# The attention branch's normalised rows are scaled by POOL inside its norm step instead of by DVE in a step of its own

## Chip, cores and metric

The kernel runs on one core of one Trainium2 chip. The metric is device time in microseconds (us) of one execution, median of three runs. The engines are named as the profile names them: PE (TensorE, matmuls), DVE (VectorE), ACT (ScalarE), POOL (GpSimd) and SP (which here only issues DMAs).

## What is computed

Eight images of 64 channels by 64 by 64 go through three stages: a 3x3 involution, an attention branch with low-rank queries and keys and an MLP, and a feed-forward net whose expert is chosen by a route. The stage that matters here is the head of the attention branch, which normalises twice: the tower's own norm, and the branch's first norm of what comes out.

```python
h = _L0_tok_ref(x, ...)
h = h + _L0_attn_ref(_layernorm(h, axis=-1), ...)        # _layernorm: (x - m) / sqrt(v + eps)
h = h + _L0_ffn_ref(_layernorm(h, axis=-1), ...)
# in _L0_attn_ref
h = layernorm(x, ln1_g, ln1_b)                           # x is the tower's normed h
xm = h @ Wx + bx
q = softmax(xm @ Wq, axis=-1); k = softmax(xm @ Wk, axis=-2); v = xm @ Wv
fx = attn + x
```

The kernel keeps two arrays for this: `zn`, the rows scaled for the inner norm (what the logits and the pooling read), and `z`, the rows after the tower's norm alone (what the residual reads).

## The kernel before

An image lies as 128 partitions (two halves of 64 channels) by 2048 elements, that is 32 rows of 64 each. Most steps work on a quarter (`c`, 512 elements) or a half (`g`, 1024 elements) of it.

The five engines each run a queue of their own, in order. What stands in a queue is written out by hand in the table `SLOT_ORDER`: one **turn** of the table does a part of the work of four images, stage A (involution) of the newest image, B (attention) of the one before, M (MLP) and C (feed-forward) of the two before that; a plus or minus behind the letter takes one image earlier or later. Each engine picks from the table the steps that it has a function for. There are 11 turns, counted here from 0: in turns 0 to 2 the pipeline fills, turns 3 to 7 are full, turns 8 to 10 drain. Turns 3 to 6 are a hardware loop over pairs. Semaphores tie the queues to each other.

The steps around the change:

- `stats0` (DVE, L835 `BATCH_NORM_STATS2`) takes mean and variance of each row of the involution's result `h0`.
- `norm0` (POOL, L499 on) turns these into scales: a dozen instructions on 16 numbers a partition, two of them powers (L494 and L512), with the subtraction of the mean between them (L508, 128x1024). It stands in the table once a half: `A norm0 0` late in a turn, `A+ norm0 1` early in the next one. The last of its instructions (L514) raises `scale_ready`.
- `scale` (DVE, L844 to L847) waits for `scale_ready`, multiplies half an image of `zn` by row scales (L846) and raises `zn_ready`. `B- scale 0` stands at the end of a turn, between two `stats` steps; `B scale 1` stands in the next turn, between the filters (L829, `wide`) and the low halves of the MLP's activations (L941, `ge_lo`).
- `first_norm`, the step `z` (POOL, L521), waits for `zn_ready` and for `lo2`, and writes the half of `z`. `lo2` is raised by `split2` (DVE, L921), which has then read the last image's `z`.
- `zt` (PE, L1084; its result is taken out by ACT, L567) waits for `zn_ready` and transposes `zn`.
- Behind `norm0 0` POOL has `fx 0` (L525), then in the next turn `norm2 0`, `norm3 1`, `fx 1`, `norm2 1` (each ends with L530 or L535), `z 0`, `norm0 1`, `z 1`. ACT's `apply2` (L592) and `apply3` (L608) wait for norm2 and norm3.

A run of DVE's queue early in a full turn is: `y` (L813) twice, `xrun` (L825, a copy from SBUF to SBUF), `split2` (L921), `z3T` (L936), `ge_lo` (L941), `y`, `xrun`, `y`. PE's first filter matmul (L1049) waits for all four `y`.

Of the kernel before, what the change touches and what calls it, by code (L numbers as in the profile page):

```python
# [24 lines left out]
ALU = mybir.AluOpType  # L25
# [3 lines left out]
P = 128  # L29
IMAGES, CH, ROWS, W = 8, 64, 64, 64  # L30
# [44 lines left out]
def after(eng, sem, value):  # L75

    if not isinstance(value, int) or value > 0:
        eng.wait_ge(sem, value)


class Banks:
# [40 lines left out]
  B+ apply2 1, M ft 1, A conv 0, C z3t 2, A conv 1, B+ norm2 0, M w1 0 0, A regroup 0, B+ split2 1, C z3t 3,  # L122
  M w1 0 1, M low 0, M+ norm3 1, A conv 2, B logits 0, A regroup 1, A conv 3, C z3t 0, A prepare 0, M w1 0 2,
  B zt 1, M w1 0 3, M w2 0 0, A filters 0 0, M w1 1 0, A filters 1 0, M low 1, B logits 1, M w1 1 1, A filters 0 1,
  A filters 1 1, M w2 0 1, M ft 2, B+ fx 1, A filters 0 2, B scale 1, M w1 1 2, M w2 0 2, A patches 0, B+ norm2 1,
  M w1 1 3, M low 2, A filters 1 2, M ft 3, B z 0, M w2 0 3, B zt 2, A filters 0 3, M w1 2 0, A filters 1 3,
  M low 3, B zt 3, M w1 2 1, M stats3 0, B logits 2, M w2 1 0, B logits 3, A regroup 2, M w1 2 2, M w2 1 1, C wi 0,
  A regroup 3, A patches 1, A patches 2, M w2 1 2, A load, A patches 3, M low 4, B kmax, M w1 2 3, A+ norm0 1,
# [4 lines left out]
  M low 6, M w2 3 0, M low 7, B experts, M apply3 0, M w2 3 1, B attend 0, M w2 3 2, A involve 3, A prepare 3,  # L133
  B stats2 0, M w2 3 3, C e2 0, B fx 0, B attend 1, C e1 2, B qt 1, B stats2 1, C wi 4, C e2 1, M stats3 2,
  M stats3 3, C e1 3, C e2 2, C wi 5, M split3 0, B attend 2, C e1 4, C e2 3, B stats2 2, C e1 5, C e2 4, C wi 6,
  B attend 3, A stats0 2, B- scale 0, C wi 7, C e1 6, C e2 5, C e1 7, C e2 6, B stats2 3, A stats0 3, B- zt 0,
  C e2 7, B apply2 0, C out 0, C out 1, B split2 0, C out 2, M apply3 1, M- ft 0, M split3 1, C out 3, C- z3t 1
"""

# [7 lines left out]
def tower_kernel(nc, A, out):  # L147
    ctx = ExitStack()
    with ctx:
        def sb(name, shape, dt=F32):  # L150
            return ctx.enter_context(nc.sbuf_tensor(name, shape, dt))

        def sem(name):
            return ctx.enter_context(nc.semaphore(name))


        consts = sb("consts", [P, sum(w for _, w in CONSTANTS)])
        at = {}
        for name, w in CONSTANTS:
# [36 lines left out]
        zn = sb("zn", [P, COLS])  # L196
# [23 lines left out]
        st = {k: sb(f"st{k}", [P, 8, HR]) for k in (0, 2, 3)}  # L220
# [67 lines left out]
        z_ready, scale_ready, zn_ready = sem("z_ready"), sem("scale_ready"), sem("zn_ready")  # L288
# [24 lines left out]
        def before(im, n=1):  # L313
            return Image(im.i - n, None, None)

        def run(steps, images):

            for name, stage, *args in slot_order():
                if name in steps and stage in images:
                    steps[name](images[stage], *args)  # L320

        def slots(eng, steps, first={}, second={}):


            def peeled(s):
                return {k: Image(s - n, (s - n) // 2, (s - n) % 2) for k, n in LAG.items() if 0 <= s - n < IMAGES}

            last = max(LAG.values())
            for s in range(last):
                run({**steps, **({0: first, 1: second}.get(s, {}))}, peeled(s))  # L330
            pairs = (IMAGES - last) // 2
            with eng.Fori(0, pairs) as j:
                for d in range(2):
                    run(steps, {k: Image(2 * j + (last + d - n), j + (last + d - n) // 2, (last + d - n) % 2)
                                for k, n in LAG.items()})
            for s in range(last + 2 * pairs, IMAGES + last):
                run(steps, peeled(s))

        def tiles(ap):
            return ap.rearrange("p (t w) -> p t w", w=W)  # L340
# [117 lines left out]
        def _(pool):  # L458
# [38 lines left out]
            def half(ap, g):  # L497
                return tiles(ap)[:, HT * g:HT * g + HT, :]

            def spread(s, k):  # L500
                return s[:, k, :].unsqueeze(2).to_broadcast([P, HT, W])

            def norm0(im, g):
                after(pool, z_ready, 2 * (im.i - 1) + (g + 1))
                link, s = statistics(0, im, g)
                bank_b.full(pool, before(im), "pool")

                link(pool.tensor_tensor(half(zn[:, :], g), half(h0[im.p][:, :], g), spread(s, 0), ALU.subtract))  # L508
                link(pool.tensor_tensor(s[:, 4, :], s[:, 7, :], s[:, 7, :], ALU.mult))
                link(pool.tensor_tensor(s[:, 4, :], s[:, 4, :], s[:, 5, :], ALU.mult))  # L510
                link(pool.tensor_tensor(s[:, 4, :], s[:, 4, :], c_eps, ALU.add))
                link(pool.tensor_tensor(s[:, 6, :], s[:, 4, :], neg_half[:, 0:HT], ALU.pow))  # L512
                pool.tensor_tensor(s[:, 2, :], s[:, 4, :], s[:, 6, :], ALU.mult)
                pool.tensor_tensor(s[:, 1, :], s[:, 6, :], s[:, 7, :], ALU.mult).then_inc(scale_ready, 1)  # L514
                assert link_count[0] == (g + 1) * LN_STEPS[0]

            def first_norm(im, g):
# [15 lines left out]
            def norm3(im, g):  # L533
                link, s = statistics(3, im, g)
                pool.tensor_tensor(s[:, 1, :], s[:, 0, :], s[:, 7, :], ALU.mult).then_inc(n3_rows, 1)  # L535
                assert link_count[3] == (g + 1) * LN_STEPS[3]

            slots(pool, {"norm0": norm0, "z": first_norm, "norm2": norm2, "fx": fx, "norm3": norm3})


# [113 lines left out]
        def _(dve):  # L654
# [185 lines left out]
                after(dve, scale_ready, 2 * (im.i - 1) + (c // 2 + 1))  # L840
                stats(0, h0[im.p], c)

            def scale(im, g):
                dve.wait_ge(scale_ready, 2 * im.i + (g + 1))  # L844
                v = tiles(zn[:, :])[:, 16 * g:16 * g + 16, :]
                dve.tensor_tensor(v, v, st[0][:, 1, 16 * g:16 * g + 16].unsqueeze(2).to_broadcast([P, 16, W]),  # L846
                                  ALU.mult).then_inc(zn_ready, 1)  # L847

            def kmax(im):
                bank_b.taken(dve, im, "logits", CHUNKS - 1)  # L850
                dve.tensor_reduce(kmx[:, :], lg[:, :, HKR:2 * HKR].rearrange("p t k -> p k t"), AX.X,
                                  ALU.max).then_inc(k_step, 1)
# [105 lines left out]
            def add_ffn(im, c):  # L958
                b = bank_c.full(dve, im, "out", c)
                v = chunk(h1[im.p], c)  # L960
                dve.tensor_tensor(v, psum[:, b, :], v, ALU.add).then_inc(freed[b], 1)  # L961

            slots(dve, {"conv": conv, "regroup": regroup, "filters": filters, "stats0": stats0, "scale": scale,
                        "kmax": kmax, "stats2": stats2, "stats3": stats3, "low": low,
                        "kshift": kshift, "qmax": qmax, "qsum": qsum, "pool": pool, "mix": mix, "mixt": mixt, "attend": attend, "split2": split2,
                        "split3": split3, "ft": ft, "z3t": z3t, "w2": w2, "out": add_ffn},
                  first={"prepare": prepare}, second={"experts": experts})
# [290 lines left out]
```

## Time and profile before

| | |
|---|---|
| median of 3 runs | 839.08 us (838.82 to 841.34) |
| the profiled execution | 839.79 us, of it the span of instructions 837.9 us |
| PE busy | 688.8 us, 82% of the span |
| ACT busy | 620.5 us, 74% |
| DVE busy | 570.7 us, 68% |
| POOL busy | 414.7 us, 49% |

The times of runs are of the whole execution; rows of the trace count from the first instruction. Busy shares are means over turns in which different engines end the waits, so they say little about what one instruction is worth.

### The profile page before, as it was taken

To read this page: it belongs to the slowest core of one execution; us is meant where nothing else is said; L and a number is where in the kernel's file an instruction comes from. 1 tells how busy PE (TensorE), PEld (TensorE's weight loads), DVE (VectorE), ACT (ScalarE), POOL (GpSimd) and SP (SyncE) were. 2 spreads that over 40 slices of the span, in tenths; PEclk is the share of its full clock that TensorE was granted. 3 is DMA by queue.
4 is the path that set the end of the run, shared out by engine and by line. 5 is a ranking of instruction groups with operands and counts; after the bars stand their busy time and mean duration, and the time that the engine had idled before them with its cause. 6 is when DMAs were issued, how large, how long until landed. Compare 5 with 4: busy or idle time off the path is not lost.

```text
span 837.9 us, 18165 instructions
## 1 busy us (share of the span) xinstructions
PE 688.8 (82%) x6201; PEld 473.4 (56%) x6201; DVE 570.7 (68%) x1463; ACT 620.5 (74%) x1168; POOL 414.7 (49%) x666
## 2 busy tenths in 40 slices
PE   2866855984689979997899889996999879978987
PEld 0545742773377567755676567754774756554444
DVE  6756774997599639965797569856995488356121
ACT  1224208775978898988888898889788988899753
POOL 0083359259924982298327851796159713803100
PEclk9989676996799999999999999999999799969999
DMA  6250171005000520041104120312000300120132
GB/s 82 60 106 1 28 124 2 2 3 77 1 1 4 77 58 20 3 78 41 39 3 62 42 51 2 54 33 70 1 3 25 78 1 6 45 54 1 30 90 59
DMA packets 60849, 31.80 MB, mean 38 GB/s; under 512 B 42644, under 2 KB 55636, under 8 KB 60756
## 3 DMA queue, kind: packets, MB, share of 16 engines
q1 hardware_dynamic: 59280, 30.59, 19.1%
q8 instruction: 53, 0.87, 0.5%
q10 hardware_dynamic: 1476, 0.01, 0.2%
q14 instruction: 40, 0.33, 0.1%
HBM read 20.09 MB, written 10.50 MB: 37 GB/s over the span
## 4 chain that ended last, share of the span: by engine, by line
PE 37%; ACT 27%; DVE 21%; issue 10%; POOL 3%; DMA 1%; ACTq 1%; DVEq 0%; POOLq 0%
ACT z L592 9%; ACT normed L608 8%; PE psum L1197 7%; PE psum L1192 5%; PE psum L1049 3%; DVE bn L835 3%; PE psum L1057 2%; PE psum L1141 2%; ACT gelu L622 2%; DVE y L813 2%; PE psum L1091 2%; PE psum L1204 2%; PE psum L1178 2%; DVE xrun L825 2%; DVE kmx L885 2%
## 5 line engine op out<-in xcount | busy, mean ns | idle before, releaser
L494 POOL TENSOR_TENSOR st<-st,neg_half 128x16 f32<-128x16 f32 x48 | 139.9, 2915 | 3.8
L484 POOL TENSOR_TENSOR st<-bn 128x16 f32<-128x16 f32 x48 | 13.6, 282 | 214.3 <-DVE bn L835 214.3
L622 ACT ACTIVATE gelu<-psum,b_col 128x512 f32<-128x512 f32 x128 | 86.9, 682 | 14.3 <-PE psum L1165 13.7
L592 ACT ACTIVATE z<-z,st 128x64 f32<-128x64 f32 x256 | 86.4, 427 | 3.0 <-issue 1.7
L608 ACT ACTIVATE normed<-h,st 128x64 f32<-128x64 f32 x256 | 86.4, 428 | 0.4 <-POOL st L535 0.4
L941 DVE TENSOR_TENSOR ge_lo<-gelu,ge_hi 128x1024 f16<-128x1024 f32 x64 | 78.0, 1228 | 3.6 <-ACT ge_hi L627 3.3
L521 POOL TENSOR_TENSOR z<-zn,st 128x1024 f32<-128x1024 f32 x16 | 36.6, 2291 | 88.2 <-DVE zn L846 76.4
L1148 PE MATMUL psum<-ident,sp 128*128 128x128 f16 x512 | 46.3, 248 | 39.5 <-DVE sp L921 26.7
L961 DVE TENSOR_TENSOR h<-psum,h 128x512 f32<-128x512 f32 x32 | 22.0, 689 | 73.7 <-PE psum L1204 73.5
L627 ACT ACTIVATE ge_hi<-gelu 128x1024 f16<-128x1024 f32 x64 | 67.7, 1057 | 5.9
L1192 PE MATMUL psum<-hid_a,ew 128*128 128x512 f32 x128 | 69.9, 629 | 1.1 <-ACT wide L640 0.7
L1148 PEld LDWEIGHTS psum<-ident,sp 128*128 128x128 f16 x512 | 39.4, 115 | 54.5 <-issue 21.8
L1197 PE MATMUL psum<-hid_b,ew 128*128 128x512 f32 x128 | 69.9, 631 | 0.2 <-ACT hid_b L635 0.2
L835 DVE BATCH_NORM_STATS2 bn<-h 128x6 f32<-128x64 f32 x512 | 69.1, 215 | 0.0
L1204 PEld LDWEIGHTS psum<-fo_w,wide 128*128 128x128 f32 x512 | 66.2, 203 | 0.9
L1204 PE MATMUL psum<-fo_w,wide 128*128 128x64 f32 x512 | 65.1, 284 | 0.0
L557 ACT ACTIVATE xpatch<-psum 108x512 f32<-108x512 f32 x64 | 37.2, 597 | 35.2 <-PE psum L1057 34.5
L1178 PE MATMUL psum<-w_hi,ge_hi 128*128 128x64 f16 x512 | 58.8, 196 | 4.3 <-DVE ge_lo L941 4.3
L927 DVE TENSOR_TENSOR sp<-normed,sp 128x1024 f16<-128x1024 f32 x16 | 21.6, 1351 | 55.6 <-ACT sp L614 55.6
L1178 PE MATMUL psum<-w_lo,ge_hi 128*128 128x64 f16 x512 | 58.5, 195 | 0.0
L1178 PE MATMUL psum<-w_hi,ge_lo 128*128 128x64 f16 x512 | 58.5, 195 | 0.0
L1178 PEld LDWEIGHTS psum<-w_hi,ge_hi 128*128 128x128 f16 x512 | 48.0, 100 | 12.6 <-DVE ge_lo L941 7.2
(208 smaller groups left out, 1890.2 us busy)
## 6 DMA issues: line engine op xcount, KB each, us to landing
ew<-expert_w SPq DMA_DIRECT2D x64, 129.0 KB, 2.1
out<-h SPq DMA_DIRECT2D x64, 128.0 KB, 2.3
xpad<-in_x SPq DMA_DIRECT2D x8, 288.0 KB, 5.6
xpad<-in_x SPq DMA_DIRECT2D x8, 272.0 KB, 4.5
xpad<-in_x SPq DMA_DIRECT2D x8, 256.0 KB, 6.3
expert_w<-sp SPq DMA_DIRECT2D x2, 1024.0 KB, 11.5
xpad<-in_x SPq DMA_DIRECT2D x8, 240.0 KB, 6.5
consts<-in_constants SPq DMA_DIRECT2D x1, 230.0 KB
```

Of the source, the lines that this page charges most:

```text
L494: link(pool.tensor_tensor(s[:, 7, :], s[:, 6, :], neg_half[:, 0:HT], ALU.pow))
L592: ins = act.activation(u[:, t, :], v[:, t, :], ACT.Identity, scale=s[:, 7, t:t + 1], bias=s[:, 1, t:t + 1])
L608: ins = act.activation(u[:, t, :], v[:, t, :], ACT.Identity, scale=s[:, 7, t:t + 1], bias=s[:, 1, t:t + 1])
L622: act.activation(gelu[:, u % 2, f, :], psum[:, b, :], ACT.Gelu, bias=b1_col[:, f:f + 1]).then_inc(freed[b], 1)
L627: act.activation(ge_hi[:, u % 3, :, :], gelu[:, u % 2, :, :], ACT.Copy).then_inc(ge_high, 1)
L835: ins = dve.bn_stats(bn[kind][:, t, :], ap[:, W * t:W * t + W])
L941: dve.tensor_tensor(ge_lo[:, u % 3, :, :], gelu[:, u % 2, :, :], ge_hi[:, u % 3, :, :], ALU.subtract).then_inc(ge_low, 1)
L1148: mm = pe.transpose(o[:, P * k:P * k + P], src[:, TPC * c + k, :], ident16[:, :])
L1178: mm = pe.matmul(psum[:, b, W * t:W * t + W], g[:, u % 3, f, n:n + P], w[:, f, :], start=False, stop=(f == 1 and g is ge_lo), skip_group_c ...
L1192: pe.matmul(psum[:, b, :], ew[:, s % WE_RING, 0:HID], hid_a[:, s % 2, :], start=True, stop=True).then_inc(filled[b], 1)
L1197: pe.matmul(psum[:, b, :], ew[:, s % WE_RING, HID:2 * HID], hid_b[:, s % 2, :], start=True, stop=True).then_inc(filled[b], 1)
L1204: mm = pe.matmul(psum[:, b, W * k:W * k + W], hid_c[:, TPC * c + k, :, :].rearrange("p hh c -> p (hh c)"), fo_w[:, :], start=False, stop=T ...
```

## The change

`scale` leaves the table and DVE's queue. In POOL's `norm0` two lines are added: a wait for POOL's own last scale, and the same multiply, on POOL. `zn_ready` is now raised by POOL. Nothing else moves, and no DMA is touched.

```diff
-  A filters 1 1, M w2 0 1, M ft 2, B+ fx 1, A filters 0 2, B scale 1, M w1 1 2, M w2 0 2, A patches 0, B+ norm2 1,
+  A filters 1 1, M w2 0 1, M ft 2, B+ fx 1, A filters 0 2, M w1 1 2, M w2 0 2, A patches 0, B+ norm2 1,
...
-  B attend 3, A stats0 2, B- scale 0, C wi 7, C e1 6, C e2 5, C e1 7, C e2 6, B stats2 3, A stats0 3, B- zt 0,
+  B attend 3, A stats0 2, C wi 7, C e1 6, C e2 5, C e1 7, C e2 6, B stats2 3, A stats0 3, B- zt 0,
...
                 pool.tensor_tensor(s[:, 1, :], s[:, 6, :], s[:, 7, :], ALU.mult).then_inc(scale_ready, 1)
+                pool.wait_ge(scale_ready, 2 * im.i + (g + 1))
+                pool.tensor_tensor(half(zn[:, :], g), half(zn[:, :], g), spread(s, 1), ALU.mult).then_inc(zn_ready, 1)
...
-            def scale(im, g):
-                dve.wait_ge(scale_ready, 2 * im.i + (g + 1))
-                v = tiles(zn[:, :])[:, 16 * g:16 * g + 16, :]
-                dve.tensor_tensor(v, v, st[0][:, 1, 16 * g:16 * g + 16].unsqueeze(2).to_broadcast([P, 16, W]),
-                                  ALU.mult).then_inc(zn_ready, 1)
```

POOL's queue in the loop, at the end of `norm0 1` and in `z 1` (`st` are the row statistics), before:

```order
L513 TENSOR_TENSOR st<-st 128x16 [waits ln_step0]
L514 TENSOR_TENSOR st<-st 128x16
L520 REGISTER_ALU [waits lo2]
L521 TENSOR_TENSOR z<-zn,st 128x1024 [waits zn_ready]
L484 TENSOR_TENSOR st<-bn 128x16 [waits bn_done3]
```

and now:

```order
L513 TENSOR_TENSOR st<-st 128x16 [waits ln_step0]
L514 TENSOR_TENSOR st<-st 128x16
L515 REGISTER_ALU
L516 TENSOR_TENSOR zn<-zn,st 128x1024 [waits scale_ready]
L523 TENSOR_TENSOR z<-zn,st 128x1024 [waits zn_ready,lo2]
L484 TENSOR_TENSOR st<-bn 128x16 [waits bn_done3]
```

The multiply of `zn` (L516) stands between the last scale and `z`, whose line is now L523; the same row comes in behind `norm0 0`, ahead of `fx 0`.

DVE's queue in the loop, in the middle of a turn among the filters, before:

```order
L932 COPY fT<-psum 128x1024 [waits filled3]
L78 REGISTER_ALU
L829 TENSOR_TENSOR wide<-psum,consts 108x8x64 [waits filled0]
L844 ISA
L846 TENSOR_TENSOR zn<-zn,st 128x1024 [waits scale_ready]
L940 REGISTER_ALU
L941 TENSOR_TENSOR ge_lo<-gelu,ge_hi 128x1024 [waits ge_high]
```

and now:

```order
L928 COPY fT<-psum 128x1024 [waits filled3]
L78 REGISTER_ALU
L831 TENSOR_TENSOR wide<-psum,consts 108x8x64 [waits filled0]
L936 REGISTER_ALU
L937 TENSOR_TENSOR ge_lo<-gelu,ge_hi 128x1024 [waits ge_high]
```

The row of `zn` and its wait for `scale_ready` are gone, and `ge_lo` follows the filters directly; the wait that used to let POOL's `z 1` start only here is gone with it. Everything else in DVE's queue keeps its order.

## Rows read from the trace of the kernel before

**Rows 1.** Page, chain that ended last, by engine.
```profile
PE 37%; ACT 27%; DVE 21%; issue 10%; POOL 3%; DMA 1%; ACTq 1%; DVEq 0%; POOLq 0%
```
**Rows 2.** Groups by form: engine, shapes, count | busy, mean ns | idle before, releaser.
```profile
L521 POOL TENSOR_TENSOR z<-zn,st 128x1024 f32<-128x1024 f32 x16 | 36.6, 2291 | 88.2 <-DVE zn L846 76.4 <-DVE sp L921 11.8
...
L846 DVE TENSOR_TENSOR zn<-zn,st 128x1024 f32<-128x1024 f32 x16 | 19.4, 1216 | 4.2 <-POOL st L514 4.2
```
**Rows 3.** Waits: total us, times, longest.
```profile
PE psum L1084 <- DVE zn L846: 11.7, 4, 5.4
```
**Rows 4.** Timeline, DVE, turn 5: start, us, line, tiles.
```profile
405.57 0.39 DVE L825 COPY xrun<-xpad 128x432 f32<-128x432 f32 x1
405.87 1.22 DVE L921 TENSOR_TENSOR sp<-z,sp 128x1024 f16<-128x1024 f32 x1
...
407.73 1.22 DVE L941 TENSOR_TENSOR ge_lo<-gelu,ge_hi 128x1024 f16<-128x1024 f32 x1
408.98 0.69 DVE L813 SCALAR_TENSOR_TENSOR y<-psum,y 32x512 f16<-32x512 f32 x1
...
410.11 0.69 DVE L813 SCALAR_TENSOR_TENSOR y<-psum,y 32x512 f16<-32x512 f32 x1
```
**Rows 5.** Timeline, POOL, the same stretch.
```profile
403.97 0.22 POOL L514 TENSOR_TENSOR st<-st 128x16 f32<-128x16 f32 x1
418.17 2.82 POOL L521 TENSOR_TENSOR z<-zn,st 128x1024 f32<-128x1024 f32 x1 [13.98 <-DVE zn L846]
```
**Rows 6.** Windows: stretch, length, busy of PE, PEld, DVE, ACT, POOL, clock, DMA, GB/s.
```profile
194.85:218.12 23.27, 9.47 (x39) 5.89 (x39) 12.10 (x51) 13.71 (x36) 21.86 (x38) 0.51 0.09 21
410.90:421.20 10.30, 10.25 (x108) 8.86 (x109) 9.90 (x14) 7.54 (x11) 2.82 (x1) 1.00 0.01 2
```
**Rows 7.** Timeline, DVE, turn 3.
```profile
218.68 2.40 DVE L927 TENSOR_TENSOR sp<-normed,sp 128x1024 f16<-128x1024 f32 x1 [3.35 <-ACT sp L614]
...
226.73 1.66 DVE L825 COPY xrun<-xpad 128x432 f32<-128x432 f32 x1
```
**Rows 8.** Timeline, POOL, turn 3.
```profile
218.09 1.90 POOL L521 TENSOR_TENSOR z<-zn,st 128x1024 f32<-128x1024 f32 x1
...
226.25 1.90 POOL L508 TENSOR_TENSOR zn<-h,st 128x1024 f32<-128x1024 f32 x1 [0.17 <-POOL st L494]
```
**Rows 9.** Timeline, POOL, then DVE, a power and a split in turn 5.
```profile
394.86 2.91 POOL L494 TENSOR_TENSOR st<-st,neg_half 128x16 f32<-128x16 f32 x1
...
395.74 1.22 DVE L927 TENSOR_TENSOR sp<-normed,sp 128x1024 f16<-128x1024 f32 x1 [3.69 <-ACT sp L614]
```
**Rows 10.** Timeline, POOL, then ACT, the last of norm2 and apply2, turn 5.
```profile
388.11 0.22 POOL L530 TENSOR_TENSOR st<-st 128x16 f32<-128x16 f32 x1
...
397.38 1.77 ACT L592 ACTIVATE z<-z,st 128x64 f32<-128x64 f32 x5 [1.67 <-issue]
```
**Rows 11.** Timeline, ACT, apply2 in turn 3.
```profile
218.55 1.75 ACT L592 ACTIVATE z<-z,st 128x64 f32<-128x64 f32 x5
```
**Rows 12.** Timeline, DVE, turn 4.
```profile
316.20 1.24 DVE L921 TENSOR_TENSOR sp<-z,sp 128x1024 f16<-128x1024 f32 x1
...
318.08 1.22 DVE L941 TENSOR_TENSOR ge_lo<-gelu,ge_hi 128x1024 f16<-128x1024 f32 x1
...
320.46 0.69 DVE L813 SCALAR_TENSOR_TENSOR y<-psum,y 32x512 f16<-32x512 f32 x1
```
**Rows 13.** Timeline, POOL, turn 4.
```profile
315.97 0.39 POOL L514 TENSOR_TENSOR st<-st 128x16 f32<-128x16 f32 x1
```
**Rows 14.** Timeline, DVE, turns 0 and 2.
```profile
54.33 1.23 DVE L846 TENSOR_TENSOR zn<-zn,st 128x1024 f32<-128x1024 f32 x1 [4.22 <-POOL st L514]
...
151.61 1.22 DVE L941 TENSOR_TENSOR ge_lo<-gelu,ge_hi 128x1024 f16<-128x1024 f32 x1
```
**Rows 15.** Timeline, POOL, the end of norm0 1 in turn 2.
```profile
149.08 0.22 POOL L514 TENSOR_TENSOR st<-st 128x16 f32<-128x16 f32 x1
```
**Rows 16.** Chain that ended last, turn 2.
```profile
155.50 1.13 DVE zn L846
```

More of the change, by code:

```diff
@@ L961, in add_ffn @@
                 dve.tensor_tensor(v, psum[:, b, :], v, ALU.add).then_inc(freed[b], 1)
-            slots(dve, {"conv": conv, "regroup": regroup, "filters": filters, "stats0": stats0, "scale": scale,
-                        "kmax": kmax, "stats2": stats2, "stats3": stats3, "low": low,
+            slots(dve, {"conv": conv, "regroup": regroup, "filters": filters, "stats0": stats0, "kmax": kmax, "stats2": stats2, "stats3": stats3, "low": low,
                         "kshift": kshift, "qmax": qmax, "qsum": qsum, "pool": pool, "mix": mix, "mixt": mixt, "attend": attend, "split2": split2,
```

## The prediction, on record before the changed kernel ran

> **What bounds the kernel now.** I read the chain that ended last first. It is spread over PE, ACT and DVE, and POOL has 3% of it [rows 1]: no engine binds alone, the stages of a turn bind in sequence. So the question is where in a turn the two edits lie: the multiply that leaves DVE, and the one that comes into POOL.
>
> The groups show what invites the change. DVE's 16 multiplies take 1.216 us each, 19.4 us in all, and POOL stands idle for 76.4 us in front of its `z` step because DVE comes late to its multiply [rows 2]. In turn 5 POOL has the scales at 404.19 and can start `z 1` only at 418.17, 13.98 us later [rows 5]. PE itself has waited for the multiply 4 times, 11.7 us in all, 5.4 of them at one of these [rows 3].
>
> Then the timelines of a full turn. From 405.57 to 410.80 DVE runs without a pause through a copy, a split, `ge_lo` and the last two `y` [rows 4], and PE's filters wait for the last `y`; this stretch is DVE's. From 410.90 to 421.20 PE is busy for 10.25 of 10.30 us [rows 6]: this stretch is PE's, and DVE's second multiply lies in it, beside PE. These two stretches decide. The first is the place to which POOL's work will move.
>
> **What is removed.** 16 DVE instructions of 1.22 us. In the full turns `scale 1` lies in PE's stretch [rows 6], so its 1.22 us is hidden by PE and worth nothing. `scale 0` lies at a turn's end beside the feed-forward matmuls, worth nothing either. In turn 2 the chain does run through it, 1.13 us at 155.50 [rows 16]: worth 1.1. In turn 0 DVE waited 4.22 us for POOL at its multiply [rows 14]; that idle time goes, but what was behind it (`stats0 3`) had nobody waiting.
>
> **What is added.** 16 POOL instructions. The nearest rows are POOL's `z`, same shape and operands: 1.90 us when undisturbed [rows 8], 2.82 when not [rows 5]. With 0.08 for POOL's wait on itself each norm0 grows by 1.98 us. Unhindered, a multiply on POOL is thus 0.7 longer than on DVE, which costs 0.7 at 54 us [rows 14], where POOL, DVE and PE follow each other.
>
> By the Trainium skill, GPSIMD Engine Reference, section 4.1 (Engine selection), a two-input elementwise operation is about 2x slower on GPSIMD than on VectorE. The rows say 1.56x (1.90 to 1.22). By the page the multiply would be an estimated 2.4 us and my sum about 3 us higher.
>
> **What moves, on POOL.** Behind `norm0 0` stand `fx 0`, `norm2 0`, `norm3 1`, `fx 1`, `norm2 1`, `z 0`. In the full turns all come up to 2.5 later. ACT needs the last of norm2 at 397.38 and has it at 388.33 [rows 10]: 9 us of cover, cost nothing. `z 0` waits for `lo2` anyway, 2.4 us after norm2, so norm0 1 starts as before. In turn 3 there is no cover: POOL is busy 21.86 of the 23.27 us from 194.85 to 218.12 [rows 6], `z 0` follows norm2 directly at 218.09 [rows 8], and ACT starts apply2 at 218.55 [rows 11]. The 1.98 less 0.43 of slack is 1.5 us late for ACT, of which some 0.5 comes back because `xrun` at 226.73 then waits less for POOL. Cost 1.0.
>
> **What moves, against DVE.** This is the term that decides. DVE and POOL block each other when both read SBUF. `xrun` takes 0.39 us [rows 4]; beside POOL's L508, which started 0.5 before it, it took 1.66 [rows 7, 8]. A split on DVE (L927) takes 1.22 [rows 9]; beside POOL's `z` it took 2.40, until 1.09 after POOL's end [rows 7, 8]. The other way round POOL's `z` at 418.17 took 2.82, because `ge_lo` had started first [rows 5]. So whoever starts first finishes, the other one starts after it; a blocked DVE instruction ends about 1.08 after POOL's (a split or a `ge_lo`) or 0.25 after (`xrun`). Instructions of DVE with one operand in PSUM (`y`, `wide`, `z3T`) pass untouched.
>
> Until now DVE's late multiply kept POOL's `z 1` out of DVE's stretch. Now POOL does both 1.9 us pieces as soon as it can, which is inside it.
>
> - Turn 5. Multiply 404.3 to 406.2. `xrun` (405.57) is held, ends 406.5 instead of 405.96: +0.5. The split ends 407.6 and releases `lo2`; `z 1` runs 407.7 to 409.6. `ge_lo`, due at 408.2, is held until 409.6 and ends 410.7 instead of 408.95. The last `y` starts at 411.8 instead of 410.11: **+1.7**.
> - Turn 4. The scales are done at 316.36, when the split (316.20 to 317.44) is already under way [rows 12, 13]. Multiply 317.35 to 319.25. `ge_lo` (318.08) is held, ends 320.3: +1.0. Then POOL's `z 1` is held by it, 320.2 to 322.1, and holds the second `xrun` (due 321.1) until 322.4. The last `y` at 322.4 instead of 320.46: **+2.0**. Turns 6 and 7 stand as turn 4 does.
> - Behind the last `y` comes PE's own stretch, 10.25 of 10.30 busy, so nothing of it is caught up there.
>
> Sum for turns 4 to 7: 1.7 + 3 x 2.0 = 7.7.
>
> - Turn 2. Scales at 149.30 [rows 15], multiply to 151.3, `z 1` 151.4 to 153.3, and `ge_lo` at 151.61 [rows 14] ends 154.4 instead of 152.83. +1.5, then -1.1 for the removed multiply if DVE paces there, nothing if PE does. I take +0.4 and, with what is left of the 0.7 of turn 0, 1.0 for turns 0 to 2.
> - Turn 3 has the same meeting of `z 1` with a `ge_lo` in the filters: +1.3 beside the 1.0 above, 2.3.
> - Turn 8: no filters and ACT in front, 0.
>
> In all 1.0 + 2.3 + 7.7 = 11.0. On the profiled execution's 839.79 that gives 850.8; it stands 0.7 above the median, so 850.1, say **850**.
>
> Bounds of the disputed cost, per full turn: 0 if DVE starts first each time and only POOL waits; 3.0 if POOL gets both pieces in one go (317.35 to 321.2, `ge_lo` ending 322.3). I take what the order of starts gives.
>
> One rule speaks for a larger loss. POOL's power at 394.86 runs 2.91 us, and DVE's split started inside it and still took 1.22 [rows 9]: a power on 16 numbers does not hold DVE up. By the Trainium skill, SBUF — State Buffer, section "Who interferes with whom", the port pair shared by DVE and GpSimd is held for the full instruction, so a power would block as a multiply does. The row speaks against that for powers.
>
> **The rivals.**
> 1. *One meeting instead of two.* In a full turn only one piece holds DVE up, because the other falls beside `y` or `z3T`. Speaks for it: the `ge_lo` of turn 4 starts only 0.7 after the multiply; against it: two pieces of 1.9 in 4.7 us of DVE's stretch leave little room. Some 1.0 a turn: 839.1 + 3.3 + 4 x 1.0 = 846.
> 2. *POOL waits, not DVE.* DVE's run is dense, and POOL gets in only where DVE is on PSUM. Then -1.1 in turn 2, +0.7 in turn 0, something in turn 3: about 839, no change. Against it: the 1.66 and 2.40 of [rows 7], both inside such runs.
> 3. *Faster.* DVE, not PE, paces the stretch after 410.9: it is busy 9.90 of 10.30 there [rows 6]. Then each of turns 2 to 7 loses 1.13 (6.8), and if POOL's pieces also miss DVE, -6.8 + 0.7 gives 833. It decides from the point where PE shows waits for `wide` or `ge_lo` in that stretch; it has 0.05 us in all.
> 4. *Powers block too.* norm2's power, 2.5 later than now, would lie on the split of `z` in turns 3 to 7: 1 us each more, 855. The row of 395.74 speaks against it.
>
> **How the numbers follow.** Forecast (both pieces meet DVE, 847.5 to 853): 0.58. Rival 1 (842 to 847.5): 0.22. Rival 2: 0.09. Rival 3: 0.08. Rival 4: 0.03. A measurement of this kernel tells about 0.3%, 2.5 us, from no change. Faster by more than that 0.08, within it 0.09, slower 0.83. Predicted 850. The range leaves out rivals 2, 3 and most of 4: **842 to 855**.
>
> **What would show it.** In the trace after: POOL's new L516 at 1.9 us where alone; in turns 4 to 7 `z` directly behind it or behind the split, within 5 us of the scales and no longer 14 [rows 5]; a `ge_lo` or `xrun` of 1.5 us or more between the split and the last `y`; PE's wait before L1049 grown by about 2 a turn; the time from the split of turn 4 to that of turn 5, now 89.7 [rows 4, 12], about 2 longer; norm2 in turn 3 ending after 219.5. I am wrong if `xrun` and `ge_lo` keep their 0.39 and 1.22 there, or if they stretch and PE's filters do not start later.

## The result and the profile after

| | before | after |
|---|---|---|
| median of the comparison | 840.21 us (838.82 to 841.46) | 858.81 us (853.72 to 860.32) |
| the profiled execution | 839.79 us | 860.02 us |
| its span, mean granted clock | 837.9 us, 0.928 | 858.2 us, 0.910 |

The ratio is 1.0215, 95% interval 1.0183 to 1.0248: slower, by 18.6 us in the medians and 20.2 us between the two profiled executions. The interval lies clear of no change and leaves open only whether it is more or less than 2%. The prediction was 850 (842 to 855). The direction came as forecast, and so did the meetings of POOL and DVE; a second loss of 8.1 us behind them, as large as the first, was not in the forecast, and the time lies above the range.

**POOL's new multiply and its `z`.** The groups of the changed kernel, as in [rows 2].

```profile
L523 POOL TENSOR_TENSOR z<-zn,st 128x1024 f32<-128x1024 f32 x16 | 34.9, 2180 | 2.5 <-DVE sp L917 1.5
L516 POOL TENSOR_TENSOR zn<-zn,st 128x1024 f32<-128x1024 f32 x16 | 31.5, 1970 | 1.3
```

POOL's share of the chain that ended last went from 3% to 8%. Its multiply takes 1.90 us where it is alone and 1.97 in the mean. The 88.2 us for which POOL used to stand idle ahead of `z` are down to 2.5: the pieces start as soon as POOL can start them.

**Turn 4 in DVE's stretch.** Timeline of the changed kernel, DVE and then POOL.

```profile
318.67 1.24 DVE L917 TENSOR_TENSOR sp<-z,sp 128x1024 f16<-128x1024 f32 x1
...
320.55 2.50 DVE L937 TENSOR_TENSOR ge_lo<-gelu,ge_hi 128x1024 f16<-128x1024 f32 x1
...
323.81 1.25 DVE L827 COPY xrun<-xpad 128x432 f32<-128x432 f32 x1
325.09 0.69 DVE L815 SCALAR_TENSOR_TENSOR y<-psum,y 32x512 f16<-32x512 f32 x1
```

```profile
318.80 1.20 POOL L514 TENSOR_TENSOR st<-st 128x16 f32<-128x16 f32 x1
320.07 1.90 POOL L516 TENSOR_TENSOR zn<-zn,st 128x1024 f32<-128x1024 f32 x1
322.12 2.70 POOL L523 TENSOR_TENSOR z<-zn,st 128x1024 f32<-128x1024 f32 x1
```

These are the two meetings that the prediction drew for turn 4. The multiply starts 0.48 us ahead of `ge_lo`, which then takes 2.50 instead of 1.22 and ends 1.08 after POOL. `z`, already under way, runs beside the second `xrun`, which takes 1.25 instead of 0.39 and ends 0.24 after it. The time from the split to the last `y` is 6.42 us; before it was 4.26 [rows 12]. So the last `y` is 2.2 later.

**Turn 5**, the same two engines.

```profile
413.22 0.74 DVE L827 COPY xrun<-xpad 128x432 f32<-128x432 f32 x1
413.88 1.21 DVE L917 TENSOR_TENSOR sp<-z,sp 128x1024 f16<-128x1024 f32 x1
...
415.73 2.42 DVE L937 TENSOR_TENSOR ge_lo<-gelu,ge_hi 128x1024 f16<-128x1024 f32 x1
...
419.32 0.69 DVE L815 SCALAR_TENSOR_TENSOR y<-psum,y 32x512 f16<-32x512 f32 x1
```

```profile
411.81 1.90 POOL L516 TENSOR_TENSOR zn<-zn,st 128x1024 f32<-128x1024 f32 x1
415.17 1.90 POOL L523 TENSOR_TENSOR z<-zn,st 128x1024 f32<-128x1024 f32 x1 [1.45 <-DVE sp L917]
```

`xrun` is held by the multiply, `ge_lo` by `z`, which starts right behind the split. From `xrun` to the last `y` it is 6.10 us, before 4.54 [rows 4]: 1.6 late.

**What came behind, and was not forecast.** Windows of the changed kernel (stretch, length, busy of PE, PEld, DVE, ACT, POOL, granted clock, DMA share, GB/s): in turn 4 the end of DVE's stretch and then the beginning of PE's; in turn 5 the beginning of PE's stretch.

```profile
320.50:324.80 4.30, 2.39 (x28) 1.46 (x25) 4.24 (x4) 3.55 (x6) 4.16 (x2) 1.00 0.00 0
324.80:331.60 6.80, 5.68 (x20) 4.29 (x21) 4.15 (x6) 1.28 (x2) 0.02 (x1) 0.50 0.00 0
420.10:424.30 4.20, 4.14 (x18) 3.34 (x19) 2.88 (x4) 0.69 (x1) 0.00 (x0) 0.59 0.00 0
```

The granted clock of 0.50 is 1.2 GHz, where the kernel before has 2.4 GHz (a clock of 1.00) in all of this stretch. PE's own timeline in turn 4 shows what it had done before the clock fell, and how long the same matmuls then took: the wait for `ge_lo`, the wait for the last `y`, then eight products (L1086) and the first MLP product behind the filters (L1173).

```profile
323.11 0.20 PE L1173 MATMUL psum<-w_hi,ge_hi 128*128 128x64 f16 x1 [0.74 <-DVE ge_lo L937]
...
325.92 1.07 PE L1044 MATMUL psum<-y,tap_w 99*108 99x192 f16 x3 [2.29 <-DVE y L815]
...
328.92 1.92 PE L1086 MATMUL psum<-qk_w,zT 128*128 128x128 f32 x8
...
332.41 0.21 PE L1173 MATMUL psum<-w_hi,ge_hi 128*128 128x64 f16 x1
```

The same matmuls in turn 4 of the kernel before, where PE did not wait for `ge_lo`:

```profile
321.30 0.61 PE L1049 MATMUL psum<-y,tap_w 99*108 99x192 f16 x3 [1.05 <-DVE y L813]
...
322.83 1.05 PE L1091 MATMUL psum<-qk_w,zT 128*128 128x128 f32 x8
...
325.00 0.21 PE L1178 MATMUL psum<-w_hi,ge_hi 128*128 128x64 f16 x1
```

From the first filter matmul to that MLP product it is 3.70 us before and 6.49 after, for the same list of matmuls without a wait between them. The distance of 2.8 us stays the same over the next 130 matmuls.

In turn 5 the waiting is in two pieces:

```profile
418.21 0.20 PE L1173 MATMUL psum<-w_hi,ge_hi 128*128 128x64 f16 x1 [0.99 <-DVE ge_lo L937]
...
420.15 0.85 PE L1044 MATMUL psum<-y,tap_w 99*108 99x192 f16 x3 [1.42 <-DVE y L815]
```

In turn 5 of the kernel before PE waited 1.03 us for `y` and not at all for `ge_lo`. So the waits together grew from about 1.0 us to 3.03 in turn 4 and 2.41 in turn 5. The loss behind them can be worked out from the windows: 4.14 us busy at a mean of 0.59 hold 1.7 us less work than at full clock, 5.68 us at 0.50 hold 2.8 less.

A table of events from the two traces splits the 20.2 us. It goes by how much later the same `y` starts in the changed kernel, behind turn 7 by how much later `split2` starts; turn 3 counts from the last `y` of turn 2 to the first of turn 4.

| part | predicted | measured |
|---|---|---|
| turns 0 to 2 | 1.0 | 0.8 |
| turn 3 | 2.3 | 1.7 |
| first to last `y`, turns 4, 5, 6, 7 | 2.0, 1.7, 2.0, 2.0 = 7.7 | 2.2, 1.6, 2.2, 2.2, in all 8.0 |
| from the last `y` on to the next turn, turns 4, 5, 6, 7 | 0 | 3.0, 1.7, 1.7, 1.7 = 8.1 |
| turn 8 and after | 0 | 1.6 |

**Turn 3.** Timeline of POOL, then ACT and DVE, as in [rows 8, 11, 7].

```profile
221.19 0.36 POOL L532 TENSOR_TENSOR st<-st 128x16 f32<-128x16 f32 x1
...
235.92 1.90 POOL L516 TENSOR_TENSOR zn<-zn,st 128x1024 f32<-128x1024 f32 x1
```

```profile
221.58 1.44 ACT L594 ACTIVATE z<-z,st 128x64 f32<-128x64 f32 x4 [1.37 <-POOL st L532]
```

```profile
235.01 0.69 DVE L815 SCALAR_TENSOR_TENSOR y<-psum,y 32x512 f16<-32x512 f32 x1
```

ACT waits 1.37 us for norm2, the 1.5 that was forecast. The 1.3 for `z 1` against a `ge_lo` did not come: the multiply starts only at 235.92, after the last `y` at 235.01.

**Turn 8.** DVE, POOL, and the piece of the chain that ended last.

```profile
691.67 2.57 DVE L937 TENSOR_TENSOR ge_lo<-gelu,ge_hi 128x1024 f16<-128x1024 f32 x1 [1.72 <-ACT ge_hi L629]
```

```profile
691.25 1.91 POOL L523 TENSOR_TENSOR z<-zn,st 128x1024 f32<-128x1024 f32 x1
```

```profile
691.67 2.57 DVE ge_lo L937
```

There is no filter here, but a `ge_lo` that waited for ACT was on the chain, and POOL's `z` had started 0.42 before it: it took 1.35 us longer than its 1.22. Not all of that reaches the end. Up to the reduction `kmx` at 703.42 the kernel has lost 0.7 us of turn 8's 1.5; the other 0.8 are lost between 709 and 715, where the granted clock fell once more and PE got through 37 matmuls in the time in which it did 66 before (window 690:696, clock 1.00).

```profile
709.00:715.00 6.00, 5.48 (x37) 2.62 (x34) 5.97 (x14) 5.94 (x7) 1.91 (x10) 0.72 0.00 0
```

**A power beside a split.** POOL's norm2 comes later now, and its power lies on the split of `z` in each of turns 3 to 7. Turn 5, POOL and DVE:

```profile
395.11 2.91 POOL L494 TENSOR_TENSOR st<-st,neg_half 128x16 f32<-128x16 f32 x1
396.80 1.23 DVE L917 TENSOR_TENSOR sp<-z,sp 128x1024 f16<-128x1024 f32 x1 [1.57 <-ACT sp L602]
```

All five of these splits take 1.22 to 1.23 us, no more than in the kernel before [rows 12].

### The profile page after: what moved, and what is told of

The parts are those of the page before. It is cut to its first block, busy times and chain, and to the rows that moved or that the text cites. A ratio compares the mean times of both kernels' runs of the same rounds, so it can differ in the third digit from the quotient of the medians.

```text
span 858.2 us, 18165 instructions
## 1 busy us (share of the span) xinstructions
PE 706.8 (82%) x6201; PEld 486.2 (57%) x6201; DVE 562.4 (66%) x1447; ACT 621.6 (72%) x1168; POOL 451.7 (53%) x682
## 4 chain that ended last, share of the span: by engine, by line
PE 38%; ACT 25%; DVE 17%; issue 10%; POOL 8%; DMA 1%; ACTq 1%; DVEq 0%; POOLq 0%
ACT z L594 8%; ACT normed L610 7%; PE psum L1192 6%; PE psum L1187 5%; PE psum L1044 4%; POOL st L494 3%; PE psum L1086 2%; DVE bn L837 2%; PE psum L1052 2%; PE psum L1173 2%; DVE xrun L827 2%; ACT gelu L624 2%; PE psum L1136 2%; PE psum L1199 2%; PE psum L1159 2%
## 5 line engine op out<-in xcount | busy, mean ns | idle before, releaser
L937 DVE TENSOR_TENSOR ge_lo<-gelu,ge_hi 128x1024 f16<-128x1024 f32 x64 | 83.7, 1317 | 4.6 <-ACT ge_hi L629 4.2
L1173 PE MATMUL psum<-w_hi,ge_hi 128*128 128x64 f16 x512 | 59.4, 196 | 7.1 <-DVE ge_lo L937 7.1
L1173 PE MATMUL psum<-w_hi,ge_lo 128*128 128x64 f16 x512 | 59.0, 196 | 0.0
L1173 PE MATMUL psum<-w_lo,ge_hi 128*128 128x64 f16 x512 | 59.0, 196 | 0.0
L1173 PEld LDWEIGHTS psum<-w_hi,ge_hi 128*128 128x128 f16 x512 | 48.2, 101 | 16.9 <-DVE ge_lo L937 11.8
L923 DVE TENSOR_TENSOR sp<-normed,sp 128x1024 f16<-128x1024 f32 x16 | 20.2, 1263 | 55.0 <-ACT sp L616 55.0
L831 DVE TENSOR_TENSOR wide<-psum,consts 108x512 f32<-108x512 f32 x64 | 43.2, 688 | 17.0 <-PE psum L1044 15.4
```

What stands on the lines that cost most here:

```text
L937: dve.tensor_tensor(ge_lo[:, u % 3, :, :], gelu[:, u % 2, :, :], ge_hi[:, u % 3, :, :], ALU.subtract).then_inc(ge_low, 1)
L1173: mm = pe.matmul(psum[:, b, W * t:W * t + W], g[:, u % 3, f, n:n + P], w[:, f, :], start=False, stop=(f == 1 and g is ge_lo), skip_group_c ...
```

## The experiments

Two theories for the 8.1 us behind the last `y`. A: PE's longer wait brings the granted clock down, and the stretch behind it runs slower. B: POOL's pieces, or a shifted order of starts, hold DVE up in PE's stretch too. All shifts below are those of the profiled execution against that of the kernel before. They hold a difference from run to run that has nothing to do with the edit: by the start of turn 1 it came to 1.2 us in the control (experiment 7) and to 2.2 in experiment 6, where nothing but a memset in the preparation differs up to there, and behind turn 8 the control gains 2.6 on the kernel before. So shifts are read here as what they gain from one turn to the next in turns 1 to 7, where the control's gain is less than 0.1 us a turn. The kernel before ran beside each (838.75 us for 1 to 3, 839.58 for 4, 5 and the first of 8, 840.03 for the rest).

**1. PE kept busy, nothing else.** The changed kernel, with matmuls of zeros where PE waits.

```diff
+            def keep_busy(n):
+                for _ in range(n):
+                    pe.matmul(psum[:, 5, :], ones3[:, 0:P], zeros[:, :], start=False, stop=False, skip_group_check=True)
...
+                if (hh, r) == (0, 0) and not (isinstance(im.i, int) and im.i < 3):
+                    keep_busy(9)
...
+                if (c, k) == (0, 0) and not (isinstance(im.i, int) and im.i in (0, 6, 7)):
+                    keep_busy(4)
```

> The changed kernel, with 13 matmuls of zeros a full turn (turns 3 to 7) added to PE's queue while it waits for DVE: 4 ahead of the first MLP product, 9 ahead of the first filter, 0.22 us each. Theory A (the late last y makes PE wait long enough for its granted clock to fall from 1.00 to 0.50 right behind, and the slow matmuls are the part of the loss that the prediction missed): the clock stays at 1.00 behind the first filter in turns 4 to 7, the last y stays as late as in the changed kernel, and 1.7 to 2.7 us a turn come back, about 7 to 8 in all: 850 to 852. Rival B (the missed part is DVE's own lateness with wide and ge_lo, and PE's clock is beside the path): the zeros change nothing or cost up to 1 a turn, 858 to 862.

Measured 851.57 us (850.72 to 852.58), ratio 1.0156 (1.0139 to 1.0173): added work made the changed kernel 7 us faster (5.8 against the kernel before that ran beside each). Windows of turns 5 and 4:

```profile
418.00:426.00 8.00, 7.85 (x71) 5.62 (x71) 7.13 (x11) 4.43 (x7) 0.00 (x0) 1.00 0.00 0
322.00:332.00 10.00, 9.85 (x72) 6.59 (x72) 9.56 (x12) 6.52 (x10) 6.09 (x5) 1.00 0.09 25
```

The clock stays at 1.00 at the filters in turns 4 to 7, and from the last `y` on these turns cost 0.1, 0.4, 0.0 and 0.0 instead of 3.0, 1.7, 1.7 and 1.7. The last `y` is as late as in the changed kernel (1.9, 1.6, 1.9, 2.1). What is left, 12.8 us over the kernel before, is close to the prediction's own sum of 11.0. The zeros did not come free: turn 3 lost 3.5 behind the last `y`, where the changed kernel lost nothing. PE has no wait to fill there (0.06 us ahead of the filters in the changed kernel), so the zeros stood in its way.

**2. The meetings removed.** The changed kernel, with POOL's second half waiting for the turn's last `y`.

```diff
+                if g == 1 and not (isinstance(im.i, int) and im.i == IMAGES - 1):
+                    bank_a.taken(pool, before(im, -1), "conv", CHUNKS - 1)
                 pool.wait_ge(scale_ready, 2 * im.i + (g + 1))
                 pool.tensor_tensor(half(zn[:, :], g), half(zn[:, :], g), spread(s, 1), ALU.mult).then_inc(zn_ready, 1)
```

> The changed kernel, with one more wait on POOL: the second half's multiply (and z 1 behind it) waits until DVE has done the last y of the turn. Theory A (DVE's run before the last y is held up by POOL's two pieces, and everything else in the full turns follows from that): ge_lo and xrun keep 1.22 and 0.39 there, the last y is on time, PE's clock stays up, and turns 4 to 7 cost nothing more than before unless the two pieces now hold a ge_lo among the filters: 842 to 847. Rival B (the loss comes from POOL's longer chain, norm2 and what waits for it, or from the first half's multiply): the time stays at 855 to 859.

Measured 843.03 us (841.42 to 845.82), ratio 1.0051 (1.0034 to 1.0067). DVE and POOL in turn 5:

```profile
410.19 0.38 DVE L829 COPY xrun<-xpad 128x432 f32<-128x432 f32 x1
...
412.35 1.22 DVE L939 TENSOR_TENSOR ge_lo<-gelu,ge_hi 128x1024 f16<-128x1024 f32 x1
```

```profile
415.58 1.90 POOL L518 TENSOR_TENSOR zn<-zn,st 128x1024 f32<-128x1024 f32 x1 [6.87 <-DVE y L817]
```

With POOL out of the stretch, `xrun` and `ge_lo` have their 0.38 and 1.22 again, and turns 4 to 7 together cost 0.2 us. Both the 8.0 and the 8.1 are gone: one root carries both. Norm2 is still 2.4 us later in its turn, as in the changed kernel, so its delay costs the full turns nothing.

**3. One half alone.** The second half's multiply on DVE in its old place (first diff), or the first half's (second).

```diff
-                pool.tensor_tensor(half(zn[:, :], g), half(zn[:, :], g), spread(s, 1), ALU.mult).then_inc(zn_ready, 1)
+                if g == 0:
+                    pool.tensor_tensor(half(zn[:, :], g), half(zn[:, :], g), spread(s, 1), ALU.mult).then_inc(zn_ready, 1)
```

```diff
+                if g == 1:
+                    pool.tensor_tensor(half(zn[:, :], g), half(zn[:, :], g), spread(s, 1), ALU.mult).then_inc(zn_ready, 1)
```

> One part of the change alone: POOL multiplies the first half (norm0 0), DVE still multiplies the second half in its old place. Theory A (the second half's pieces make the loss): the full turns are as long as before; what is left is the longer link in turn 0 and POOL's late norm2 in turn 3, 1 to 2.5 us together: 841 to 843. Rival B (the first half matters, as it pushes norm2, norm3 and fx back in every turn): 848 or more.

> The other part alone: DVE multiplies the first half in its old place, POOL the second half. Theory A: nearly the whole loss, last y about 2 us late and the clock at 0.50 behind it in turns 4 to 7, less the 1 to 2 of turns 0 and 3: 855 to 858. Rival B: 842 or less.

First half alone: 843.26 us (840.9 to 844.37), ratio 1.0064 (1.0046 to 1.0082), a little over the expected 841 to 843. In its trace the start of turn 4 is 2.3 late, no more than chance made by turn 1 in experiment 6; 0.7 of it came behind the last `y` of turn 2; turns 4 to 7 added 0.6. That trace is of the fastest of its four executions (840.9), so where the 4.5 us of its median lie is not shown. Second half alone: 851.51 (848.61 to 853.09), ratio 1.0148 (1.012 to 1.0175), below the expected 855 to 858. The last `y` was late by 1.9, 1.7, 1.9 and 1.9, and turns 4 to 6 paid 3.1, 1.7 and 1.7 behind it. In turn 7 the clock stayed at 1.00 and nothing was paid, and at the start of turn 4 the kernel had stood 1.7 ahead. The two excesses over 838.75, 4.5 and 12.8, add up to 17.3, near the 18.6 of the whole change. So the second half is what costs the full turns; the first half's share is shown as a sum only.

**4. One meeting instead of two.** The changed kernel, only `z 1` held until the last `y`; its multiply runs free.

```diff
                 after(pool, lo2, 2 * (im.i - 1) + (g + 1))
+                if g == 1 and not (isinstance(im.i, int) and im.i == IMAGES - 1):
+                    bank_a.taken(pool, before(im, -1), "conv", CHUNKS - 1)
                 pool.wait_ge(zn_ready, 2 * im.i + (g + 1))
```

> The changed kernel, but POOL's second z of a turn waits for that turn's last y (all turns but the last); both multiplies are free to run as they did. So in DVE's stretch of the full turns one POOL piece is left where there were two. Theory A (whoever starts first finishes; each piece inside the stretch costs what it holds up; behind it PE's stretch runs slower because the granted clock falls): the last y comes 0.5 to 1.0 us late per full turn instead of 1.7 to 2.2, the first half costs what it costs in the changed kernel (+3 to +6 by the start of turn 4), and the clock falls in fewer full turns or none: 844 to 849. Theory B (the z is what costs, the multiply slips between DVE's instructions): full turns cost nothing, 841 to 843. Theory C (the clock falls however little later the filters start): +2 to +3 a turn, 853 to 857.

Measured 850.41 us (849.55 to 853.73), ratio 1.0125 (1.0087 to 1.0163), just over theory A's 844 to 849. Turn 4, DVE and POOL:

```profile
320.80 2.50 DVE L939 TENSOR_TENSOR ge_lo<-gelu,ge_hi 128x1024 f16<-128x1024 f32 x1
```

```profile
320.32 1.90 POOL L516 TENSOR_TENSOR zn<-zn,st 128x1024 f32<-128x1024 f32 x1
```

The multiply alone makes the last `y` late by 1.3, 0.5, 1.3 and 1.3 in turns 4 to 7. The clock fell behind the three 1.3 (1.7, 1.6 and 1.7 more) and stayed up behind the 0.5. Theory B of this run, that the multiply slips between DVE's instructions, falls.

**5. Lateness without POOL.** The kernel before, with reductions on DVE ahead of the last `y` in turns 3 to 7, two and four of them; POOL's work is untouched. The diff is that with four; with two, `range(2)`.

```diff
             def conv(im, c):
+                if c == CHUNKS - 1 and not (isinstance(im.i, int) and im.i < 3):
+                    for k in range(4):
+                        dve.tensor_reduce(spare[:, k:k + 1], ones3[:, :], AX.X, ALU.max)
                 dve.wait_ge(y_hi, CHUNKS * im.i + (c + 1))
```

> The kernel before, with POOL's multiply not moved at all; DVE alone is given two reductions of 512 bf16 numbers ahead of the last y in turns 3 to 7, some 1.1 us of work whose result nobody uses. Theory A (late filters cost their lateness, and past some lateness the granted clock of the stretch behind falls too): each of turns 4 to 7 costs 1.1 if the clock stays at 1.00, and about 1.6 more in a turn where it falls: 843 to 850. Theory B (what the changed kernel loses behind the last y is POOL holding DVE in PE's stretch, not the clock): exactly 1.1 a turn and the clock at 1.00, 843 to 844. Theory C (PE's stretch catches the lateness up): 839 to 840.

> As the run with two reductions, with four: some 2.2 us of DVE work ahead of the last y in turns 3 to 7, POOL's work as before. This is the lateness that the changed kernel has there, without any POOL work in DVE's way. Theory A: the granted clock falls from 1.00 to about 0.50 right behind the filters' start in the full turns, and the turn costs 2.2 plus 1.6 to 2.7: five such turns (3 to 7), 854 to 862. Theory B (the clock is not the cause): 2.2 a turn, 847 to 850, clock at 1.00 there.

With two 849.77 us (848.83 to 849.97), ratio 1.0117 (1.0079 to 1.0155). With four 858.39 (857.41 to 858.84), ratio 1.0219 (1.0181 to 1.0258), as slow as the change itself, without a POOL instruction moved. Both times lie in theory A's ranges, but the clock fell in three of the five turns and not, as A had it for four reductions, in all. The last `y` was late by 1.2 (or 2.4) in each of the five turns; what was paid behind it in turns 3 to 7:

| | turn 3 | 4 | 5 | 6 | 7 |
|---|---|---|---|---|---|
| two reductions | 1.7 | 0 | 1.7 | 1.7 | 0 |
| four reductions | 3.1 | 0 | 0 | 1.7 | 1.7 |

Each nonzero value stands where the granted clock fell to 0.50 behind the filters' start, each zero where it stayed at 1.00. In turns 4 to 7 of the runs above it is the same: 1.6 us or more where it fell, at most 0.4 where it did not. Two windows with two reductions, turn 5 (behind a wait of 2.20 us) and turn 4 (behind one of 2.22):

```profile
416.60:420.00 3.40, 3.39 (x11) 2.52 (x12) 1.86 (x3) 0.69 (x1) 0.00 (x0) 0.50 0.00 0
```

```profile
322.00:330.00 8.00, 5.78 (x60) 4.76 (x59) 7.50 (x12) 5.09 (x9) 0.00 (x0) 1.00 0.00 0
```

So a wait of one and the same length brings the clock down in one turn and not in another. Lateness makes a fall likelier here, it does not decide it. With the last `y` on time it fell in none of 16 turns (4 to 7 of the kernel before, of experiment 2, of the first half alone and of the first version in experiment 8; PE's waits 0.98 to 1.11 us). With the last `y` late by 0.5 to 2.4 us it fell in 16 of 22 turns (the changed kernel, this experiment, the second half alone and experiment 4).

**6. The same lateness, PE kept busy.** The run with four reductions, with eleven matmuls of zeros ahead of the filters.

```diff
                 if isinstance(im.i, int) and im.i == 0 and (hh, r) == (0, 0):
                     pe.wait_ge(prep_dve, 3)
+                if (hh, r) == (0, 0) and not (isinstance(im.i, int) and im.i < 3):
+                    keep_busy(11)
```

> The run with four reductions of DVE ahead of the last y (late by 2.4 us), and PE is given eleven matmuls of zeros ahead of the filters in turns 3 to 7, some 2.4 us of work in place of 2.4 of the 3.4 us that it waits there. Theory A (the clock falls because PE waits longer, and the price beyond the lateness is that fall): the last y is as late as before, 2.4 a turn, the granted clock stays at 1.00 at the filters of turns 4 to 7, and what remains is the lateness: 850 to 853 where the run without the zeros took 858.4. Theory B (the stretch is slower for another reason, the DVE work or the order of starts): 857 to 860, no better than without the zeros, or worse by what they take.

Measured 851.8 us (850.5 to 855.12), ratio 1.0139 (1.0114 to 1.0165). PE in turn 6 with four reductions, then with the zeros as well:

```profile
511.13 0.87 PE L1053 MATMUL psum<-y,tap_w 99*108 99x192 f16 x3 [3.41 <-DVE y L817]
```

```profile
507.56 2.54 PE L1037 MATMUL psum<-zeros,ones 128*128 128x512 bf16 x11
511.13 0.61 PE L1061 MATMUL psum<-y,tap_w 99*108 99x192 f16 x3 [1.03 <-DVE y L819]
```

The windows there, in the same order:

```profile
511.30:514.80 3.50, 3.50 (x14) 2.71 (x13) 2.15 (x4) 0.69 (x1) 0.00 (x0) 0.51 0.00 0
```

```profile
508.00:517.00 9.00, 7.97 (x74) 5.85 (x73) 8.56 (x13) 4.25 (x7) 0.00 (x0) 1.00 0.01 2
```

The filters start at the same 511.13 in both, DVE has the same work, and only what PE did before differs. Turns 3 to 7 now cost 2.4 each for the lateness and 0, 0, 0.5, 0, 0 behind it. Theory A holds, B falls. What is not separated is which side of PE's pause matters, its length or the matmuls that it leaves out: the zeros change both.

**7. Control.** The kernel before, with four such matmuls in the 1.0 us that PE waits there (the diff above with `keep_busy(4)`).

> The kernel before, with four matmuls of zeros ahead of the filters in turns 3 to 7, some 0.9 us of work in place of the 1.0 us that PE waits there. Control: nothing is late and the clock is at 1.00 there in the kernel before. Theory A: no change, 838 to 840.5. Theory B (filling PE's wait has a price or a gain of its own that would colour the other runs with zeros): outside of that, 835 to 837 or 842 to 845.

Measured 839.86 us (837.62 to 841.78), ratio 1.0003 (0.9987 to 1.002). From turn 1 to turn 8 the shift stays between 1.2 and 1.5 us, so the zeros themselves neither cost nor bring anything here. The 1.2 arose in turn 0, where only a memset in the preparation differs, and behind turn 8 the shift goes to -1.1: the granted clock from 734 to 790 us was 0.91 here, and 0.82 in the same stretch of the kernel before (733 to 789). That much is chance in a shift of one execution.

**8. A version to beat both.** The kernel before, with the second half's multiply alone on POOL, held until the last `y` (the second diff of 3 and the hold of 2 together); then the same with four matmuls of zeros.

> The kernel before with only the second half's multiply on POOL, and POOL waits with it, and so with the second z, until the turn's last y (all turns but the last). Theory A: in turns 1 to 3 it gains what the same move gained unheld (1.7 us by the end of turn 3, from the multiply that leaves DVE), in turns 4 to 7 nothing is lost since no POOL piece meets DVE's stretch, and the last turn costs about 1: 837.5 to 840 beside a kernel before of 838.7. Theory B (held back, POOL's multiply and z fall on DVE's y, wide and ge_lo of PE's stretch and cost there): 842 to 847. Theory C (DVE, freed of 1.22 us in PE's stretch, lets that stretch end earlier): 833 to 836.

> The kernel before with only the second half's multiply on POOL, held with the second z until the last y, and four matmuls of zeros ahead of the filters in turns 3 to 7. Without the zeros turns 1 to 3 gained 1.4 us, and a fall of the clock behind the filters of turn 3 took 1.7 away. Theory A: with PE kept busy the clock stays up in turn 3 and the gain is kept: 837 to 839.5, at best the first version below the kernel before. Theory B (the fall of turn 3 is not set by this wait): as without the zeros, 840 to 843.

Measured 841.79 us (837.38 to 843.47), ratio 1.0017 (0.9996 to 1.0038), and with zeros 840.17 (838.63 to 843.76), ratio 1.0009 (0.9995 to 1.0022): neither is faster than the kernel before. The first lies between the ranges of its theories A and B. The second has B's time, though in its trace the clock stayed up in turn 3 as A said. The first one stood 1.4 ahead at the start of turn 3; then the clock fell behind the filters of turn 3,

```profile
233.20:236.60 3.40, 3.40 (x15) 2.82 (x13) 2.69 (x3) 0.71 (x2) 3.07 (x2) 0.50 0.00 0
```

which took 1.7 of it back. PE's waits there are no longer than in turn 3 of the kernel before, whose clock stayed at 1.00. Here and there:

```profile
232.40 0.61 PE L1053 MATMUL psum<-y,tap_w 99*108 99x192 f16 x3 [1.42 <-DVE y L818]
```

```profile
233.40 0.61 PE L1049 MATMUL psum<-y,tap_w 99*108 99x192 f16 x3 [1.42 <-DVE y L813]
```

The wait for `ge_lo` ahead of it was 0.70 us here and 0.72 there. So this fall owes nothing to a longer wait. Turns 4 to 7 were unchanged, and turn 8 lost 1.0. With the zeros it stayed 1.0 ahead through turns 3 to 7, and then lost 1.8 in turn 8, of which 1.1 came back behind it. The gain of turns 1 and 2 shows in all three traces that have the second half alone on POOL (1.2 to 1.8 us), but it is smaller than what this kernel's measurement can tell.

## Why the prediction was wrong, step by step

**The missed step** reads, in the prediction: "Behind the last `y` comes PE's own stretch, 10.25 of 10.30 busy, so nothing of it is caught up there." That nothing is caught up was right. That the stretch keeps its length was taken for granted, from its granted clock of 1.00 in [rows 6], and that was wrong: this 1.00 depends on what PE did ahead of it. With PE's waits there grown from about 1.0 us to 2.4 or 3.0, the clock fell to 0.50 in all four turns, and the stretch grew by 1.7 to 3.0 us a turn, 8.1 us in all. The sum had this term at nothing. A longer wait is not the only way to such a fall (turn 3 in experiment 8) and does not always bring one, but with the last `y` late it came in 16 of 22 turns and with the last `y` on time in none of 16. Experiment 6 shows it with DVE's and POOL's work held equal, experiment 1 on the changed kernel itself. The range missed it as well: each of its bounds was a bound of lateness, none of the clock.

By the Trainium skill, TensorE: Matmul & The Clock Gate, section "HAM oscillation — how this bites in real kernels", a wait of the matmuls for their data can throttle the array, so that each round starts slow, and the penalty is the throttled time times one half. The windows agree on the size: 4.20 us at 0.59 cost 1.7.

**The meetings in turns 4 to 7**: predicted 7.7, measured 8.0. The order of starts was right in both kinds of turn, and so were the ends of the blocked instructions: 1.08 after POOL's end for `ge_lo`, 0.24 for `xrun`. In turn 4 DVE's split held POOL's L514 (1.20 us), which put the multiply at 320.07, 0.16 behind the split's end. PE's wait for the last `y` did not grow by the forecast 2 but by 1.2 in turn 4 and 0.4 in turn 5; the rest of the lateness sits in a wait for `ge_lo` that the prediction did not name. By the Trainium skill, SBUF — State Buffer, section "Who interferes with whom", a DVE instruction with two SBUF inputs contends with a GpSimd one that reads SBUF, and issue order decides who blocks. Here `ge_lo` took 2.50 behind a multiply that had started 0.48 before it, and 1.22 in experiment 2.

**POOL's price**: 1.90 us where alone, as read from `z`, 1.56 times DVE's 1.22. The Trainium skill, GPSIMD Engine Reference, section 4.1 (Engine selection), puts a two-input elementwise operation at about 2x slower on GPSIMD than on VectorE; for this multiply the measured 1.56 decides.

**Turns 0 to 2** (1.0 predicted, 0.8 measured) are within the chance that the control shows, so their agreement says nothing. **Turn 3** (2.3 predicted, 1.7 measured) came near for a wrong reason: the late norm2 came (1.37 us of ACT's wait), the 1.3 for a meeting did not, since POOL was too late for it, and so the rest cost 1.7 where 1.0 was forecast.

**Turn 8**: "no filters and ACT in front, 0". It cost 1.5. The step looked for the filters only, but POOL's `z` met a `ge_lo` that waited for ACT (at most 0.7 of it), and the clock fell here too (0.8).

**The rivals.** One meeting (846) fell with the timelines above; run by itself in experiment 4 it costs 850.4, since the clock falls then too. POOL waits (839) and faster (833) fell: the removed multiply brought at most 1.8 us in turns 1 and 2, and nothing in turns 4 to 7 where it was tried without a meeting (experiment 8). Powers block (855) gave a time near the measured one, but that is luck: its condition came true, the power of norm2 lies on the split of `z` in each of turns 3 to 7, and no split was held.

Open: what decides, at one length of wait, in which turn the clock falls. The fastest of the changed kernel's four runs, 853.72 us at a mean clock of 0.919, may be one with fewer such falls; it has no trace, and another run with 0.919 took 857.59.

## What to carry to other kernels

When a change makes PE wait longer, cost the stretch behind the wait at the lower clock too: in the changed kernel each microsecond of lateness cost about two. A clock of 1.00 read in one version need not hold in the next. And before giving work to POOL, list what DVE reads from SBUF in the microseconds after that work can start; a wait on another engine that seems wasteful may be what keeps the two apart. A shift between two single traces carries falls of the clock that have nothing to do with the edit; a control shows how much.

## What the hardware showed that was not expected

- Eleven matmuls of zeros made a kernel faster, 858.4 to 851.8 us, with the filters starting at the same 511.13.
- Waits of PE of 2.20 and 2.22 us at one place in two turns of one execution: granted clock 0.50 behind the first, 1.00 behind the second. With four reductions it even stayed at 1.00 behind 3.4 us in turns 4 and 5.
- Behind waits of 0.7 and 1.4 us in turn 3, the same in both, the granted clock stayed at 1.00 in the kernel before and fell to 0.50 in the first version of experiment 8.
- A POOL power of 2.91 us, on 16 numbers a partition, held none of the splits that lay on it, while POOL's multiply of 1.90 us held `ge_lo` until 1.08 us after its own end.
- A fall of the clock behind the filters cost either 1.6 to 1.7 us or 3.0 to 3.1, and nothing in between, in 17 such turns of six executions.
